# Four blocks of token layers become one, and a causal mask moves from GpSimd to TensorE

### Which function is being tuned?

```python
t = _to_tokens(x)                                   # [8, 512, 96]
t = t + _L2_attn_ref(_ln_t(t), ...)                 # layer 2: attention, diagonal masked out
t = t + _L2_ffn_ref(_ln_t(t), ...)                  # layer 2: experts
t = t + _L3_attn_ref(_ln_t(t), ...)                 # layer 3: causal attention
t = t + _L3_ffn_ref(_ln_t(t), ...)                  # layer 3: experts

# attention: 6 heads of 16 channels
attn = einsum('bhnd,bhmd->bhnm', q, k) * scale
attn = softmax(where(mask, -inf, attn))             # mask: the diagonal (2), or all later tokens (3)
out = einsum('bhnm,bhmd->bhnd', attn, v) @ w_proj + b_proj

# experts: 4 experts, the 2 best of each token weigh in
probs = softmax(x @ gate_w + gate_b);  masked = probs * top2 ; masked /= sum(masked) + 1e-9
h = gelu(einsum('bsd,edh->ebsh', x, w1) + b1)       # hidden 384 = 3 blocks of 128
out = einsum('bse,ebsd->bsd', masked, einsum('ebsh,ehd->ebsd', h, w2) + b2)
```

### What does the change do?

`token_attention` and `experts` become one function, `token_layers`, with one block in which each engine runs layer 2's attention, layer 2's experts, layer 3's attention and layer 3's experts without meeting the others. What differs by layer sits in the objects L2 and L3. Buffers exist once instead of once a layer. The fills of the later stages now stand in the stage ahead:

- `drain`: TensorE, ACT and DVE mix the tail of the last attention pair with experts 0 and 1 of the first experts part.
- `gates`: the first experts part's tokens are normalised, turned and gated, and the weights split, in the last two attention bodies (6 and 7, 14 and 15). The gate's scores now lie in bank 0.
- `pair`: the last two parts of layer 2's experts (6 and 7) also turn pairs 8 and 9, make their queries, keys and values and their three parts, so SyncE can send the stacks of pair 8 and 9 then. TensorE's last bank use there is bank 1 or 0.
- In layer 3 the masks of the transposed scores are added by 12 more matmuls for each image (24 a body), and `weighted_values` waits for the exponential itself. Layer 2 keeps GpSimd's masks.
- The row of ones is written at the head of the token layers. ACT loads its tables for Exp and Gelu fewer times, and `tokens_high` stands ahead of the Exp table.

```diff
-def token_attention(nc, m, sem, layer, w, proj):
+def token_layers(nc, m, sem):
...
                 def transposed_scores(L, i, slot, u, k):
                     for t, h_, at, width in L.weight_units[k]:
+                        out = area(T_AREA[u][k])[:, at:at + width]
+                        ins = nc.tensor.matmul(out, ks[:, slot, h_, u, P * t:P * (t + 1)], qs[:, slot, h_, u, N - width:N],
+                                               start=True, stop=not L.causal)
+                        if L.causal:
+                            own = P * t - (N - width)
+                            ins = nc.tensor.matmul(out[:, own:own + P], L.mask[:, :], m.ident_b[:, :], start=False, stop=True)
...
                 def weighted_values(L, i, slot, u):
                     for k in range(TPI):
-                        pe.wait_ge(s_zero, 4 * i + 2 * u + k + 1)
+                        if L.causal:
+                            pe.wait_ge(s_ex, 6 * i + 3 * u + k + 2)
+                        else:
+                            pe.wait_ge(s_zero, 4 * i + 2 * u + k + 1)
...
                 # TensorE, body(..., gates)
+                    if gates == 1:
+                        turn_tokens(L.first)
+                    if gates == 2:
+                        gate_products(L, L.first)
...
+                    if gates == 1:
+                        pe.wait_ge(f_xT, L.first + 1)
+                    if gates == 2:
+                        pe.wait_ge(f_nm, L.first + 1)
...
                 # TensorE
+                def rest_of_part(L, i, ahead, pair):
+                    hidden(L, i, 2)
+                    result(L, i, 1)
+                    hidden(L, i, 3)
+                    pe.wait_ge(f_h, i * EH + 3 * HC + 1)
+                    if ahead:
+                        turn_tokens(i + 1)
+                    if pair == L3.first:
+                        turn(pair, 1)
+                    elif pair:
+                        turn(pair, 0)
+                        values(L3, pair - 1, 0)
+                    result(L, i, 2)
+                    if ahead:
+                        gate_products(L, i + 1)
+                    if pair:
+                        queries_keys(L3, pair, pair % 2, qk_bank(pair))
+                    result(L, i, 3)
...
+                def drain(L):
+                    last, first = L.end - 1, L.first
...
+                    transposed_scores(L, last, 1, 1, 2)
+                    pe.wait_ge(f_w, 2 + 2 * L.last)
+                    pe.wait_ge(f_xl, first + 2)
+                    pe.wait_ge(s_ex, 6 * last + 5)
+                    hidden(L, first, 0)
+                    turn_out(last, 0)
+                    pe.wait_ge(s_tk, 2 * last + 1)
+                    weighted_values(L, last, 1, 1)
+                    project(L, last, 0)
+                    hidden(L, first, 1)
+                    turn_weighted(last, 1)
+                    pe.wait_ge(s_tk, 2 * last + 2)
+                    result(L, first, 0)
+                    turn_out(last, 1)
+                    project(L, last, 1)
+                    pe.wait_ge(s_tk, 2 * last + 3)
+                    rest_of_part(L, first, True, None)
...
                 # DVE
+                def rest_of_part(L, i, ahead, pair):
+                    if ahead:
+                        tokens_normed(L, i + 1)
+                    expert(L, i, 1)
+                    if pair == L3.first + 1:
+                        lows(L3.first)
+                    add_bias(L, i)
...
-        token_attention(nc, m, sem, 2, [m.wT[0:C, M_QKV2 + t, :] for t in range(3)], m.wT[:, M_PROJ2, :])
-        experts(nc, m, sem, 2, m.ffn[0])
-        token_attention(nc, m, sem, 3, [m.qkv3[:, C * t:C * (t + 1)] for t in range(3)], m.proj3[:, :])
-        experts(nc, m, sem, 3, m.ffn[1], out)
+        token_layers(nc, m, sem)
```

More of the change, by code:

```diff
@@ L1001, in body @@
+                def body(L, i, back, ahead, gates):
+                    if back and not L.causal:
+                        masked(L, i - 1, 1)
                     if ahead:
[L1002 to L1003 removed]
+                        normed(L, i + 3)
+                    if not L.causal:
+                        masked(L, i, 0)
                     if back == 2:
[L1005 to L1008 removed]
```

934 lines of the change are left out of this document (482 added, 452 removed).

### Where does the old version spend its time?

How to read it: one execution, slowest core, us unless ns; L and a number is a source line. 1 busy time by engine, 2 the same in 40 slices (tenths; PEclk the granted TensorE clock), 3 DMA queues, 4 the chain that set the end, 5 groups by cost and what they waited for, 6 DMA issues and landing times. The chain is left out here.

```text
span 959.2 us, 18724 instructions
## 1 busy us (share of the span) xinstructions
PE 809.1 (84%) x6130; PEld 665.6 (69%) x6130; DVE 540.6 (56%) x1632; ACT 491.3 (51%) x779; POOL 320.6 (33%) x366
## 2 busy tenths in 40 slices
PE   1899986998549999859999998479988769999997
PEld 1666665988226677638999998246666558888887
DVE  4899994453437778733556554246776534444442
ACT  0366664002327777745555554237777544555553
POOL 3211115700403443243344332413553353333332
PEclk9999996999559999978999999559999969999999
DMA  3740000000064464200000000254646000000000
GB/s 83 174 55 0 0 0 1 1 0 1 14 135 92 90 123 92 51 1 2 0 0 0 0 0 1 55 110 92 127 92 121 1 0 10 9 8 8 8 8 17
DMA packets 27566, 37.95 MB, mean 40 GB/s; under 512 B 9288, under 2 KB 24352, under 8 KB 27424
## 3 DMA queue, kind: packets, MB, share of 16 engines
q1 hardware_dynamic: 27520, 37.36, 18.7%
HBM read 25.06 MB, written 12.29 MB: 39 GB/s over the span
## 5 line engine op out<-in xcount | busy, mean ns | idle before, releaser
L1584 ACT ACTIVATE ff_b_h<-ps,b 128x512 f32<-128x512 f32 x192 | 128.8, 687 | 121.7 <-PE ps L1509 121.5
L1517 PE MATMUL ps<-w,ff_b_h 128*128 128x96 f32 x1536 | 181.8, 275 | 6.7 <-ACT ff_b_fT L1573 6.7
L1517 PEld LDWEIGHTS ps<-w,ff_b_h 128*128 128x128 f32 x1536 | 178.5, 192 | 10.5 <-issue 7.3
L1657 DVE SCALAR_TENSOR_TENSOR tok<-ps,ff_b_gate,tok 128x96 f32 (+1 forms) x224 | 56.0, 311 | 137.0 <-PE ps L1517 137.0
L1314 DVE TENSOR_REDUCE at_b_mf<-ps 128x4 f32<-128x1024 f32 (+2 forms) x96 | 100.2, 1080 | 33.3 <-PE ps L1052 33.3
L995 POOL TENSOR_SCALAR_AFFINE_SELECT at_b_pT<-at_b_pT 128x768 f32<-128x768 f32 x64 | 66.0, 1032 | 152.2 <-ACT at_b_pT L1238 151.5
L1050 PE MATMUL ps<-keys,at_b_qs 96*128 96x256 bf16 (+1 forms) x384 | 74.7, 279 | 33.7 <-DMA keys<-at_parts 26.2
L618 DVE SCALAR_TENSOR_TENSOR ca_qk<-ps,dw,ca_qk 96x225 f32<-96x225 f32 (+1 forms) x256 | 97.6, 447 | 2.1 <-ACT ca_qk L467 2.1
L1238 ACT ACTIVATE at_b_pT<-ps 128x1024 f32<-128x1024 f32 (+2 forms) x96 | 86.8, 916 | 23.2 <-PE ps L1057 20.8
L1509 PE MATMUL ps<-ff_b_xh,ff_b_wh 96*128 96x512 f32 x192 | 81.7, 425 | 2.5 <-POOL ff_b_xl L1451 2.5
L1050 PEld LDWEIGHTS ps<-keys,at_b_qs 96*128 96x128 bf16 x384 | 40.0, 105 | 54.0 <-issue 31.8
(11 more groups left out here) (231 smaller groups left out, 1534.0 us busy)
## 6 DMA issues: line engine op xcount, KB each, us to landing
at_parts<-at_b_part SPq DMA_DIRECT2D x96, 96.0 KB
at_b_qs<-at_parts SPq DMA_DIRECT2D x16, 288.0 KB, 4.2
keys<-at_parts SPq DMA_DIRECT2D x16, 288.0 KB, 5.3
at_b_qs<-at_parts SPq DMA_DIRECT2D x16, 192.0 KB, 5.7
keys<-at_parts SPq DMA_DIRECT2D x16, 192.0 KB, 6.3
w<-in_L_ffn_w SPq DMA_DIRECT2D x4, 576.0 KB
chan<-in_x SPq DMA_DIRECT2D x4, 384.0 KB, 5.4
at_b_qs<-at_parts SPq DMA_DIRECT2D x16, 96.0 KB, 6.5
```

Of the source, the lines that this page charges most:

```text
L1517: ins = nc.tensor.matmul(ps[:, 6 + e % 2, C * t:C * (t + 1)], h[:, e % 2, j, P * t:P * (t + 1)], f.w2[:, e * HC + j, :], start=(j == 0), s ...
L1584: nc.scalar.activation(h[:, e % 2, j, :], ps[:, 3 * (e % 2) + j, :], ACT.Gelu, bias=f.b1[:, e * HC + j:e * HC + j + 1]).then_inc(s_h, 1)
L1657: ins = nc.vector.scalar_tensor_tensor(fin[:, t, :] if last and e == E - 1 else tok, ps[:, 6 + e % 2, C * t:C * (t + 1)], gate[:, tile, e] ...
```

### How fast was the old version?

| | |
|---|---|
| time, median of 3 runs | 959.2 us (958.6 to 959.73) |
| the profiled execution's own time | 960.89 us |
| its span | 959.2 us |
| granted TensorE clock, mean | 0.917 |
| PE busy | 809.1 us, 84% |
| PE weight loads busy | 665.6 us, 69% |
| DVE busy | 540.6 us, 56% |
| ACT busy | 491.3 us, 51% |
| POOL busy | 320.6 us, 33% |

### What did the forecast say?

Bound by stage borders, where TensorE waits and then runs slow. Gains of 12.1, 10.7 (layer 3's attention into experts) and 19.1 us, less 5.9 for masks and 0.5 at the start, give 35.5: 923 us, range 908 to 938.

### Faster or slower?

The edit saved 4.0% of the run time.

The changed kernel takes 919.1 us (median of 4 runs, 917.6 to 926.5) where the kernel before takes 958.9; the ratio of the runs is 0.960 with a 95% interval of 0.955 to 0.965. The profiled execution took 919.66 us with a span of 918.0 us and a mean clock of 0.95. The forecast was 923 us, range 908 to 938.

What follows compares the result with a forecast made beforehand.

Steps and rivals of the forecast that it cites:

- Border A: Layer 2's attention into its experts: 40.0 us becomes 25.9, gain 14.1, net 12.1 us after 2.0 paid in the last bodies.
- The last bodies: Last two attention bodies of each layer: early tokens and gates cost 2.0 us a layer, bounds 0 to 2.6.
- Border B: Layer 2's experts into layer 3's attention: scores start 20.2 us earlier, some 5 us stall left; net 19.1 us, bounds 18 to 25.
- the half clock in the first body: First causal body behind the stall: slow clock assumed, 18.2 us plus 1.1 for masks; full clock about 5 us shorter.
- waits that move to another semaphore: At the stage borders: the prediction is wrong if waits move so, or if bodies grow by more than 1.5 us.
- Masks: Causal bodies 9 to 15: 24 mask matmuls cost TensorE 0.84 us each body, 5.9 us in all, bounds 0 to 10.1.
- what GpSimd no longer does frees nothing: Layer 3's attention: taking masks off GpSimd gains 0, since TensorE waited for them only at the drains, 1.4 us.
- Start: Head of the token layers: GpSimd's 0.52 us memset ahead of layer 2's first normalisation costs 0.5 us.
- R1: Causal stage: masks vanish in TensorE's waits and the first causal body has full clock; 911 us, chance 0.20.
- R2: Attention drains: the fill doesn't hide, TensorE waits for late weight splits ahead of the first hidden; 936 us, chance 0.16.
- R3: Layer 2's experts into layer 3's attention: no overlap, pair 8's stack as late as before; 942 us, chance 0.04.
- R4: Causal attention: TensorE falls to half clock from the 5 us stall and stays there; 1023 us, chance 0.03.

Runs made afterwards that it cites:

- e5: Changed kernel, but both drains finish the last attention pair before experts 0 and 1 of the first part; early gates and weights stay: 921.4 us, ratio 0.961.
- e6: e5's kernel with the first experts part's tokens, gates and weights made behind the attention's tail again, still in one block: 942.9 us, ratio 0.983.
- e8: Kernel before the change, with only layer 3's masks of the transposed scores put on TensorE: 962.1 us, 1.0044 of the kernel before.
- e1: Changed kernel with layer 3's masks of the transposed scores back on GpSimd: 919.1 us, ratio 0.959 to the kernel before.
- e4: Changed kernel with 18 unread matmuls on TensorE between layer 2's experts and the first causal scores: 914.5 us, ratio 0.953.
- e12: e10's kernel with 10 more unread 0.23 us matmuls on TensorE behind the first 6 causal scores: 912.3 us, ratio 0.952.
- e3: Changed kernel with pairs 8 and 9 prepared one experts part earlier and TensorE waiting for pair 9's split ahead of part 7: 925.0 us, ratio 0.964.
- e10: e9's kernel with the masks of pairs 8 to 13 back on GpSimd, those of 14 and 15 on TensorE: 909.8 us, ratio 0.948.
- e9: Changed kernel with the work of GpSimd, TensorE, DVE and ACT for pairs 8 and 9 reordered at border B: 911.2 us, ratio 0.950.

### Why was the prediction right, point by point?

**Border A.** The mechanism held: the fill is hidden, and the waits left are those forecast. The forecast's 25.9 us hold both hiddens, so they are counted from the first hidden on, and they were 25.0. What I left out is the tail ahead of that mark, where the clock had dropped before (0.66 from 411 to 416 us, now 1.00): from the last maxima to the first turn out it took 48.57 − 40.0 = 8.6 us, now 32.25 − 25.0 = 7.2 to the first hidden. Both together make −16.3 in place of −14.1, a difference within the swing of this stretch. e5 and e6 put the early fill at 12.0 us at A and 10.2 at C. The mix (the forecast's 13.2 against 12.4) is not told apart from nothing: e5's 33.73 us at A lie within the 32.2 to 34.9 of the mixed kernels, its 35.46 at C 0.9 us above theirs.

**The last bodies.** 2.0 us were forecast for each layer. Layer 2 paid 1.7 to 1.8 us (125.07 to 126.91, both with a slow first body; e6, without the gates there, 123.4 us against 126.9, of which 1.8 are the clock of the first body). Layer 3 paid 0.1 to 0.3 us (106.79 us against 106.66 in e8 and 106.50 in e6). The term for layer 3 was mis-sized because I took the same price for both: in layer 2 GpSimd's masks run beside DVE's normalising, in layer 3 they don't any more. e1 bears that out: with the masks back on GpSimd the causal bodies take 106.44 us, 4.7 more than in the kernel before, which has the same masks and no early gates.

**Border B.** −18.8 against −19.1, the start of the scores 4.3 us behind TensorE's end against 5, and the half clock in the first body as taken; e4 puts 4.7 us on that clock, where I had bounded it at about 5. That the sum fits so well is in part luck, since two errors cancel. Counted from part 1, the scores start 17.9 us earlier and not 20.2: DVE's low part ends 1.9 us later than worked out, 1.32 of it TensorE's wait for GpSimd in the part before the last, which the forecast does not have, and the way through DRAM takes 13.7 us in place of 13.1. And from the scores to pair 9's maxima it takes 25.0 us, 1.0 less than before (26.0), where 1.1 more was forecast. The two waits for GpSimd, 1.32 and 1.52 us, are of the kind that the prediction named as a sign against it, waits that move to another semaphore; the large one stayed where it was put.

**Masks.** The four steady bodies take 0.70 to 0.95 us more (mean 0.79) against 0.84: right, and shown by e8 for the masks alone (mean 0.84). The step that failed is "what GpSimd no longer does frees nothing": with GpSimd's masks (e1) the last two bodies take 2.8 us more, the larger part of it in the body in which DVE is seen to be slowed and the clock falls behind TensorE's wait, and the first stretch 1.4 us more, with the clock low for longer; that the masks cause this last part is not shown, since e12 has them there too and stays at 1.00. In this kernel the two sides cancel within the noise. I had looked only for who waits for GpSimd, and the cost was on an engine that worked beside it, with the slow clock behind TensorE's longer wait.

**Start.** Forecast +0.5, measured −0.6. GpSimd's memset ran at 247.2 us, while GpSimd would have waited anyway; the stretch swings by 5 us between executions, so the rest is no finding.

**The rivals.** R1 (masks for nothing, full clock) did not happen: bodies grew by 0.75 us and the clock was 0.54. The masks cost TensorE's time, 4.9 us over the causal bodies in e8, though the weight loads were busy for 68.61 of 102 us. By the Trainium skill, "Perfetto Trace Analysis", section "Identifying the Most-Contended Engine", TensorE's headroom is judged by that share (and by the share of peak FLOPs, which I had left out); it does not say that matmuls which fit into the headroom are free, as I had read it. R2 did not happen, the splits of the weights were not waited for in either drain. R3 did not happen. R4's trigger, the half clock behind the stall, did happen, but for one body.

The forecast for a profiled execution was 925.4, the profiled execution took 919.7: 2.8 us of the difference are in the causal bodies, 2.2 at border A, 1.1 at the start. Only the first of these is more than the stretch swings by itself.

### What carries over to other kernels?

A stage border costs mostly what its fill costs. Taking away the meeting of the engines alone gave at most 3 us at A and next to nothing at C, but 5.6 us at B, where GpSimd then ran ahead into the fill; so look for an engine that has time to run ahead. Move the next stage's first steps into the stage ahead, and then look at each in-order stream at the border, since the wait goes to the next engine in turn: SyncE's transfers, then GpSimd's biases, then DVE's statistics. A stall of TensorE is to be priced with the slow clock that may follow it; here that doubled it, and filling the stall with idle matmuls gave half of it back. When work leaves an engine that nobody waits for, look at what its neighbours' operations take while it runs.

### What was not expected of the hardware?

- A wait of TensorE of 2.13 us in the middle of dense work was followed by 17 us at a mean clock of 0.60 (e3), and one of 1.43 us by some 4 us at 0.50 to 0.81 (e1); one of 1.52 and one of 1.68 us at the same instruction as in e3 were not followed by it. With the same stream and the same waits ahead, the clock fell in e10 and stayed in e9. So the length of one wait does not tell here whether the clock falls. By the Trainium skill, "TensorE: Matmul & The Clock Gate", section "Part 1: The HAM clock gate", activity releases the throttle, and e4 agrees: useless matmuls in place of the stall kept the clock at 1.00.
- Operations of GpSimd and DVE that run at the same time can both come out longer. In e1 two masks of an image take 2.67 us where they meet DVE's low part, in steady bodies too, and 1.71 to 1.83 us in the last bodies, which have no low part; the subtraction that starts while a mask still runs takes 1.21 us in place of 0.55. The changed kernel still has this in layer 2, where the two rows are:

```profile
376.22 2.66 POOL L1058 TENSOR_SCALAR_AFFINE_SELECT at_pT<-at_pT 128x768 f32<-128x768 f32 x2 [6.96 <-ACT at_pT L1461]
378.08 1.21 DVE L1676 TENSOR_TENSOR ff_xn<-tok,mv 128x384 f32<-128x384 f32 x1
```
